# One pool of eight PSUM banks, a planned order that knows TensorE's tiling mode, and bank counts raised by VectorE's last instruction

## The diff under test

All eight banks form one pool. A half unit of scores takes any aligned pair of banks, with at most three of the four pairs with scores at a time; other steps, the global output sum among them, take single banks, those whose neighbour is taken first. The bank's previous user decides what TensorE waits for: an exponential's count or the bank's free count. When both halves of a unit are written, one ScalarE instruction may take both (it reads four banks). The planner tracks TensorE's tiling mode (row groups, column groups, whole array), charges 0.11 us for a change of it, and gives a bonus to steps that stay in the mode. Its step times, its weights of urgency (PULL) and its knobs are all replaced, so the order of the lists differs throughout. VectorE's steps raise a bank's count from their last instruction instead of waiting for it and raising the count by a separate one. The table keep and its load are gone (no instruction used it but an unused branch). The tables for blocks of one tile are general code; all blocks still have two tiles.

```diff
...
+KNOBS = {"half1": 2530, "half0": 4064, "whole": 0.09, "look": 0.02, "merge": 0.81, "stay": 779}
...
+    "unitg": (-6497.6, -863.4, 260.4, 10002, 3481.2, 1277.9, 2162, -2843.8),
+    "unitl": (7402.2, 3095.8, 5394.3, 6409.6, 9247.5, 3752.3, -6195.1, -3051.6),
...
+NBANK = 8
+BLOCKS = [(0, 2), (2, 2), (4, 2), (6, 2), (8, 2), (10, 2), (12, 2), (14, 2)]
+NB = len(BLOCKS)
...
+SCORE_PAIRS = 3
...
+DRAIN = 0.11
...
+def modes(k):
+
+    if k[0] == "Q":
+        return (COLS, ROWS) if k[1] == L else (ROWS, ROWS)
+    return {"pv": (COLS, COLS), "fohT": (COLS, COLS), "fw1s": (ROWS, WHOLE), "fw2s": (WHOLE, ROWS)}.get(k[1], (WHOLE, WHOLE))
...
+class Banks:
+
+
+    def __init__(self):
+        self.at = [9.5] * 3 + [0.0] * (NBANK - 3)
+        self.held = [None] * NBANK
+        self.uses = [1] * 3 + [0] * (NBANK - 3)
+        self.gate = [("free", 1)] * 3 + [None] * (NBANK - 3)
+        self.oldest = list(range(NBANK))
+        self.scored = [0.0] * (NBANK // 2)
+
+    def when(self, n):
+
+        at = sorted(self.at[i] for i in range(NBANK) if self.held[i] is None)
+        return at[n - 1] if len(at) >= n else None
+
+    def pick(self, t, n):
+
+        fit = [i for i in self.oldest if self.held[i] is None and self.at[i] <= t + 1e-9]
+        fit = [i for i in fit if i ^ 1 not in fit] + [i for i in fit if i ^ 1 in fit]
+        return fit[:n]
+
+    def hold(self, i, who):
+        self.oldest.remove(i)
+        self.oldest.append(i)
+        self.held[i] = who
+
+    def pairs(self):
+
+        return sorted((max(self.at[2 * p], self.at[2 * p + 1]), p) for p in range(NBANK // 2)
+                      if self.held[2 * p] is None and self.held[2 * p + 1] is None)
+
+    def pairs_at(self, n):
+
+        at = self.pairs()
+        return max(at[n - 1][0], sorted(self.scored)[NBANK // 2 - SCORE_PAIRS + n - 1]) if len(at) >= n else UNKNOWN
...
             for q in [queue[0] for queue in queues if queue and queue[0] in q_ready]:
-                t = max(ready[q], half[0])
-                late = half[1] > max(t, free[PE]) + knobs["whole"]
+                t = max(ready[q], one)
+                late = two > max(t, free[PE]) + knobs["whole"]
                 options[PE].append((t, urgent[q] - knobs["half0"] * late, ("qk", *q[1:], 0)))
...
+        options[PE] = [(t, v + knobs["stay"] * (modes(k if k[0] == PE else ("Q", *k[1:5]))[0] == mode), k) for t, v, k in options[PE]]
...
-            if not h and half[1] <= t + knobs["whole"]:
-                t, h = max(t, half[1]), 2
-            free[PE] = clock.run(t, ops[q][1] if h == 2 else half_time(u))
+            if not h and two <= t + knobs["whole"]:
+                t, h = max(t, two), 2
+            free[PE] = clock.run(t + DRAIN * (modes(q)[0] != mode), steps.score[q][h < 2])
...
+            both = not h and len(exps) > 1 and exps[1][0] == u and exps[1][3] <= t and banks.pairs_at(2) <= t + knobs["merge"]
+            both = both and pairs[(*u, 0)][0] < pairs[(*u, 1)][0]
+            written += 1
+            free[ACT_E] = t + steps.power[("E", *u)][not both]
...
-        scores = ctx.enter_context(nc.psum_tensor("scores", [P, 2048], F32))
-        osum_g = ctx.enter_context(nc.psum_tensor("osum_g", [P, 512], F32))
-        misc = [ctx.enter_context(nc.psum_tensor(f"misc{i}", [P, 512], F32)) for i in range(NMISC)]
+        psum = ctx.enter_context(nc.psum_tensor("psum", [P, 512 * NBANK], F32))
...
+        def wait_gate(pe, i, gate):
+
+            if gate:
+                pe.wait_ge(exp_done if gate[0] == "exp" else bank_free[i], gate[1])
 
         def take(pe, step, j=0):
 
-            i, n = TAKE[(*step, j)]
-            if n:
-                pe.wait_ge(bank_free[i], n)
+            i, _, gate = TAKE[(*step, j)]
+            wait_gate(pe, i, gate)
...
+                if half == 2:
+                    at, far = PAIR[(*u, 0)][0], PAIR[(*u, 1)][0]
+                    src = bass.AP(psum, 1024 * at + lo, [[512 * NBANK, P], [1024 * (far - at), 2], [512, 2], [1, hi - lo]])
+                    d = prob[:, n % NP].rearrange("p (r m) q -> p r m q", r=2)[:, :, :, lo:hi]
+                else:
+                    at = PAIR[(*u, half)][0]
+                    src = psum[:, 1024 * at:1024 * at + 1024].rearrange("p (m q) -> p m q", m=2)[:, :, lo:hi]
+                    d = prob[:, n % NP, 2 * half:2 * half + 2, lo:hi]
+                act.activation(d, src, ACT.Exp, scale=float(HD) ** -0.5 * QSCALE ** -2).then_inc(exp_done, 1)
...
-                if n:
-                    pe.wait_ge(exp_done, 2 * n - (half == 0))
-                banded = a == L and b >= BANDED
-                if banded:
+                    pe.wait_ge(wf_in, 16 * 14)
+                at = []
+                for r in range(2):
+                    pair, gates = PAIR[(*u, r)] if half in (r, 2) else (0, ())
+                    at += [1024 * pair, 1024 * pair + 512]
+                    for i, gate in enumerate(gates):
+                        wait_gate(pe, 2 * pair + i, gate)
...
+                    pe.wait_ge(exp_done, EXP[(n, 1)])
...
-                o = bank(s)[:].rearrange("p (h c) -> p h c", c=2 * HD)
-                link(dve.reciprocal(rec[a][:].unsqueeze(2), o[:, :, HD:HD + 1]))
-                link(dve.tensor_tensor(on[a][:].rearrange("p i d -> p (i d)").rearrange("p (h d) -> p h d", d=HD), o[:, :, 0:HD],
-                                       rec[a][:].unsqueeze(2).broadcast_to([P, 2 * H, HD]), ALU.mult))
-                dve.sem_inc(free(s), 1)
-                dve.sem_inc(on_ready[a], 1)
+                    wait_full(dve, ("onT", a, b - 1))
+                o, r = bank(s)[:, 0:n * QB].rearrange("p (h c) -> p h c", c=2 * HD), rec[a][:, 0:n * H]
+                link(dve.reciprocal(r.unsqueeze(2), o[:, :, HD:HD + 1]))
+                dve.tensor_tensor(on[a][:, 0:n].rearrange("p i d -> p (i d)").rearrange("p (h d) -> p h d", d=HD), o[:, :, 0:HD],
+                                  r.unsqueeze(2).broadcast_to([P, n * H, HD]), ALU.mult).then_inc(free(s), 1)
...
+                old = Hn[:, b % 3, 0:n] if a == G else X1[:, tiles(b)]
+                dve.tensor_tensor(X1[:, tiles(b)], src, old, ALU.add).then_inc(free(s), 1)
...
```

More of the change, by code:

```diff
@@ L86, with first, count, units_of @@
 LANDED = 20.2
-BANDED = 0
 FILL = 0.14
+DRAIN = 0.11
+def first(b):
+    return BLOCKS[b][0]
+def count(b):
+    return BLOCKS[b][1]
+def units_of(a, b):
+    return [(g, u) for g in range(KVH) for u in range(len(groups_of(b)) if a == G else 1)]
+def groups_of(b):
+    t, n = BLOCKS[b]
+    size = 4 // n
+    alone = t % size if n == 1 else 0
+    rest = [list(range(k, min(k + size, t))) for k in range(alone, t, size)]
+    return [[t, t + 1] if n == 2 else [t, *range(alone)], *rest]
+def pieces(a, b, u):
+    t, n = BLOCKS[b]
+    if a == L:
+        before = [(t - 1, 0, WIN, 0)] if t else []
+        if n == 1:
+            return before + [(t, 0, P, WIN)]
+        return before + [(t, 0, P + WIN, WIN), (t + 1, P, P, P + 2 * WIN)]
+    keys = groups_of(b)[u]
+    if n == 1:
+        return [(k, 0, P, P * i) for i, k in enumerate(keys)]
+    if u == 0:
+        return [(t, 0, QB, 0), (t + 1, P, P, QB)]
+    return [(k, 0, QB, QB * i) for i, k in enumerate(keys)]
@@ L154, in attend @@
         for u in [(a, b, *u) for u in units_of(a, b)]:
[L155 to L158, removed]
+            ps = pieces(a, b, u[3])
+            wide = sum(w for _, _, w, _ in ps)
+            kept = g and not u[3]
+            waves = sum(max(w, 200 if len(ps) > 2 else 0) for _, _, w, _ in ps) if g and count(b) == 1 else wide
+            whole = 0.01 + waves / 2400 + (0 if g else 0.11 + 4 * wide / 2400)
+            part = whole if g else 0.12 + 3 * wide / 2400
+            self.score[("Q", *u)] = (whole, part)
+            self.power[("E", *u)] = (0.055 + 4 * wide * 0.000832, 0.055 + 2 * wide * 0.000832)
+            op(("Q", *u), whole, (SP, "qT", a, b), (SP, "kT", a, b), earliest=0 if g else LANDED)
+            op(("E", *u), 2 * self.power[("E", *u)][1], ("Q", *u))
             if kept:
[L160 to L163, removed]
+                op(("M", *u), (1.42, 0.8), ("E", *u))
+            op((PE, "pv", *u), 0.03 + 4 * max(wide, 130 * len(ps)) / 2400, ("M", *u) if kept else ("E", *u), (DVE, "proj", a, b),
+               *([(PE, "pv", a, b, 0, 0)] if u[2:] != (0, 0) else []),
+               bank=[((ACT_E, "oevac", a, b), 0)] if u[2:] == (0, 0) else ())
     def close(self, a, b):
@@ L308, in make_plan @@
     queues = [[("Q", a, b, *u) for b in range(NB) for u in units_of(a, b)] for a in (G, L)]
-    units, half, current, exps, q_ready = [], [0.0, 0.0], None, [], set()
-    bank_at, holder, oldest, used, take, frees = [9.5] * NMISC, [None] * NMISC, list(range(NMISC)), [1] * NMISC, {}, {}
-    clock = Clock()
+    units, current, exps, q_ready, written = [], None, [], set(), 0
+    banks, take, pairs, frees, clock, mode = Banks(), {}, {}, {}, Clock(), WHOLE
     def release(k):
@@ L326, in finish @@
         for i, off in frees.pop(k, []):
```

(120 more changed lines are left out.)

564 lines of the change are left out of this document (273 added, 291 removed).

## What the kernel has to compute

```python
def global_latent_attn(x, ...):                    # local: same with window 32
    q, k = rope(q, BASE_G), rope(k, BASE_G)
    q, k = qk_norm(q), qk_norm(k)
    i = jnp.arange(x.shape[1])
    causal = i[:, None] >= i[None, :]
    return merge_heads(sdpa(q, k, v, causal)) @ wo
...
    x = x + global_latent_attn(rmsnorm(x, norm1_w), ...)
    x = x + local_gqa_attn(rmsnorm(x, norm2_w), ...)
...
    shared_out = silu(h @ sw1.T) @ sw2.T
    top_idx = argmax(softmax(h @ router_w.T))
    h1 = silu(einsum('btd,efd->ebtf', h, ew1))
    eo = einsum('ebtf,edf->ebtd', h1, ew2)
    routed_out = einsum('ebtd,bte->btd', eo, gate)
...
x = x + layernorm(attn(layernorm(x)))
x = x + layernorm(ffn(layernorm(x)))
```

## Where the time went without the edit

| | |
|---|---|
| time, median of 3 | 519.28 us (518.03 to 521.01) |
| span of the profiled execution | 518.7 us |
| TensorE matmul busy | 463.5 us, 89% |
| VectorE busy | 350.7 us, 68% |
| ScalarE busy | 343.3 us, 66% |
| GpSimd busy | 197.7 us, 38% |
| exponentials of scores (L853) | 352, 308.5 us |

### One profiled run, no edit

One profiled execution on the slowest core, in us unless ns is written; L12 is line 12 of the kernel. 1 busy time (PEld: TensorE's weight loads), 2 busy tenths in 40 slices (PEclk: granted clock), 3 DMA queues, 4 the chain that ended last, 5 costly groups with the idle time before them and its releaser, 6 DMA issues.

```text
span 518.7 us, 16217 instructions
## 1 busy us (share of the span) xinstructions
PE 463.5 (89%) x6353; PEld 249.4 (48%) x6353; DVE 350.7 (68%) x944; ACT 343.3 (66%) x442; POOL 197.7 (38%) x482
## 2 busy tenths in 40 slices
PE   0336888999799999999999999999999999899998
PEld 0213444455354545444454445356435445665665
DVE  1799998688875688667527383766974366782466
ACT  0143786869678888888788998886888777204010
POOL 4468564868831356325103151520530012050101
PEclk9999899999799999999999999999999999999999
DMA  7411404311040001100200002030020000001000
GB/s 208 124 42 42 88 8 83 43 43 44 1 83 3 6 7 44 43 6 8 42 3 3 6 13 37 2 54 3 2 48 8 3 6 7 3 20 33 2 1 10
DMA packets 47674, 15.97 MB, mean 31 GB/s; under 512 B 40552, under 2 KB 46960, under 8 KB 47600
## 3 DMA queue, kind: packets, MB, share of 16 engines
q1 hardware_dynamic: 44032, 12.10, 11.9%
q10 hardware_dynamic: 3568, 2.84, 1.9%
HBM read 4.31 MB, written 1.05 MB: 10 GB/s over the span
## 4 chain that ended last, share of the span: by engine, by line
PE 55%; DVE 24%; POOL 9%; issue 6%; ACT 3%; DMA 1%; SPq 1%; DVEq 0%; POOLq 0%; ACTq 0%
PE osum_g L1014 15%; PE scores L980 11%; PE misc L1124 5%; PE scores L989 5%; PE scores L974 4%; PE misc L1113 4%; PE misc L1014 3%; ACT prob L853 3%; DVE early L1253 2%; DVE early L1249 1%; DVE early L1447 1%; PE misc L949 1%; PE misc L1031 1%; DVE qe_g L1345 1%; PE misc L1086 1%
## 5 line engine op out<-in xcount | busy, mean ns | idle before, releaser
L853 ACT ACTIVATE prob<-scores 128x1024 f32<-128x1024 f32 (+3 forms) x352 | 308.5, 930 | 94.2 <-PE scores L980 92.9
L1014 PE MATMUL osum_g<-prob,V 128*32 128x256 f32 (+1 forms) x2304 | 149.7, 382 | 3.7 <-POOL prob L794 3.6
L980 PE MATMUL scores<-qT,kT 32*128 32x256 f16 (+3 forms) x1520 | 113.0, 256 | 19.5 <-DMA qT<-qe_g 11.5
L1014 PEld LDWEIGHTS osum_g<-prob,V 128*32 128x32 f32 x2304 | 62.6, 111 | 57.2 <-issue 30.7
L980 PEld LDWEIGHTS scores<-qT,kT 32*128 32x128 f16 x1520 | 39.0, 92 | 102.3 <-issue 86.3
L794 POOL TENSOR_SCALAR_AFFINE_SELECT prob<-prob 128x512 f32<-128x512 f32 x64 | 42.8, 686 | 71.7 <-ACT prob L853 71.4
L989 PE MATMUL scores<-band,identb 128*128 128x320 bf16 x309 | 45.4, 299 | 0.0
L989 PEld LDWEIGHTS scores<-band,identb 128*128 128x128 bf16 x309 | 29.8, 98 | 11.3 <-issue 0.2
L1486 DVE TENSOR_TENSOR early<-misc,oh 128x512 f32<-128x512 f32 x32 | 22.0, 688 | 17.4 <-PE misc L1124 15.9
L811 POOL TENSOR_SCALAR frs<-fmv 128x1 f32<-128x1 f32 x16 | 3.2, 202 | 78.4 <-DVE fmv L1502 78.1
L1124 PE MATMUL misc<-t2T,h1p 128*128 128x512 f16 x128 | 30.4, 380 | 1.4 <-DVE h1p L1479 1.4
(11 more groups left out here) (215 smaller groups left out, 656.7 us busy)
## 6 DMA issues: line engine op xcount, KB each, us to landing
X<-in_L_attn_hidden_dram SPq DMA_DIRECT2D x8, 128.0 KB, 4.5
early<-in_L_ffn_expert_w_dram ACTq DMA_DIRECT2D x1, 1024.0 KB, 7.6
out_dram<-X SPq DMA_DIRECT2D x16, 64.0 KB, 1.5
rope<-in_rope_dram SPq DMA_DIRECT2D x1, 256.0 KB, 3.6
early<-in_L_ffn_shared_w_dram ACTq DMA_DIRECT2D x2, 128.0 KB, 8.8
qT<-qe_l SPq DMA_TRANSPOSE x16, 2.5
keep<-in_keep_dram ACTq DMA_DIRECT2D x1, 160.0 KB, 3.0
kT<-ke_g SPq DMA_TRANSPOSE x8, 2.8
```

The source lines that it names most:

```text
L853: act.activation(prob[:, n % NP, 2 * half:2 * half + 2, lo:hi], src, ACT.Exp, scale=float(HD) ** -0.5 * QSCALE ** -2).then_inc(exp_done, 1)
L980: ins = pe.matmul(scores[:, 512 * m + c:512 * m + c + w], kT[a][rows, t % kept[a], g, :], query_rows(a, b, g, rows, q, w), start=(not band ...
L1014: ins = pe.matmul(o[32 * m:32 * m + 32, at + q:at + q + w], V[a][:, t % kept[a], V_AT[g]:V_AT[g] + 32], prob[:, n % NP, m, c:c + w], start ...
```

## Measured

New time over old: 0.9495, so faster.

The changed kernel takes 492.8 us (491.7 to 493.16), the kernel before 518.65 us on the same chip: ratio 0.9495, 95% interval 0.9466 to 0.9523, about 26 us less. The forecast was 497 us, within 481 to 514.

What follows compares the result with a forecast made beforehand. TensorE was taken to bound the kernel between start-up and tail, busy 59.14 of 60 us in 280-340 us. The terms -22 - 4 - 3 - 1 + 8 gave -22 us, 519.3 to 497 us, range 481 to 514.

Steps and rivals of the forecast that it cites:

- 22 us less TensorE time in whole score units: Score units on TensorE: three pairs of banks and the penalty for halves make roughly 60% of halved units whole, 72 x 0.31.
- 4 us by fewer mode changes: TensorE changes between scores, 128*32 products and full-size work some 240 times in 170 us; the staying bonus removes part, 4 us.
- 3 us by fewer waits for exponentials: Waits of scores for the exponentials, 6.4 us in all, lose perhaps 3 us.
- 1 us by handing banks on: In the tail, handing banks on from VectorE's last instruction takes about 1 us off.
- 8 us that ScalarE and the shared banks would take back: ScalarE, at 54.01 of 60 us, can be compressed little, and shared banks may delay other steps: 8 us back.
- half units cost TensorE time, and that it bounds the kernel while attention runs: Between start-up and tail TensorE bounds, busy 59.14 of 60 us; a half unit holds it 0.32 us, a whole 0.33.
- each unit in two halves costs 0.31 us more than a whole one: Score units on TensorE: any unit in two halves costs about 0.31 us more than one issued whole.
- some 120: Units taken as halved in the kernel before, scaled from timeline counts to 144 global and 32 local units.
- 72 forecast: Score units expected to become whole, roughly 60% of the halved ones, at 0.31 us each.
- the way to a slower kernel: Scores hold banks front and feed-forward steps need, or a longer tail, and ScalarE's gaps eat the gain: about 525 us.
- merged exponentials help slightly: On ScalarE, merged exponentials were expected to help only slightly; no size of their own was given.

## Afterwards

### Why the prediction was right, and which of its steps missed

The forecast was 497 us by 22 us less TensorE time in whole score units, 4 us by fewer mode changes, 3 us by fewer waits for exponentials, 1 us by handing banks on, less 8 us that ScalarE and the shared banks would take back. The kernel took 492.8 us, about 26 us less than before. The total held, in part by luck, since terms were missed in both directions.

The main cause of the gain is TensorE time that the order of its steps no longer wastes, about 19 of the 26 us, and most of that in score units. TensorE writes the scores of a unit whole or in two halves. In the kernel before, 94 of 176 units had their two halves apart, with another step of TensorE between them; in the changed kernel, 40. With 54 units of the changed kernel set apart again, everything else in place, it took 513.7 us, 19.2 us more, and TensorE's busy time rose by 17.8 us. A unit apart costs about 0.31 us: 1.01 instead of 0.70 us for the unit with the step between. A smaller part is V products that follow each other directly, 35 times against 14 before: a pair holds TensorE 1.65 us where two single ones hold it 2.00 us, and setting the units apart also broke up 13 such pairs. The other cause is the handing-on of banks, 7.1 us: VectorE's last instruction raises the bank's count itself, where VectorE used to wait for its end and raise the count separately.

- That half units cost TensorE time, and that it bounds the kernel while attention runs: held. TensorE's busy time fell by 28.6 us (463.5 to 434.9), the score products alone by 21.2 us (113.0 to 91.8). That the span fell by 28.7 us, almost the same, is chance in part: 5.6 us of the busy time were filler matmuls, which only fill gaps.
- That each unit in two halves costs 0.31 us more than a whole one: wrong as stated. It holds only where the halves are apart. With all 92 whole units of the changed kernel split into adjacent halves the time rose by only 4.0 us, and a global unit split so still held TensorE 0.33 us where the halves ran side by side. Runs of eight score matmuls in the timeline had been read as whole units, about 20 of them in 170 us, yet the lists of the kernel before have 19 whole global units in the entire kernel; most of those runs were adjacent halves. So 155 units were in halves, not some 120. The number of units made whole came out (71 more, 72 forecast), and the term of 22 us was near the measured 19 by luck, since 54 units fewer were apart, each of which costs what was assumed for every half, and part of the 19 us is V products. What should have been counted, in the lists, is whether the two halves of a unit stand next to each other.
- That fewer changes of mode bring 4 us more on their own: the size is plausible, but it was not measured by itself. The changes fell from 528 to 424, and setting 54 units apart brought back 53 of them, so half of this lies within the 19 us. What staying in a mode saves depends on the step. For V products it shows: with 21 more pairs in a row they took 5.8 us less of TensorE (173.4 to 167.6). The two further changes around a score half that was set apart cost nothing beyond the half's own 0.32 us. A local unit in two halves took 1.28 us and whole 0.92 us, but 0.24 of these 0.36 us are its key products apart, and only 0.12 us are left for two further changes.
- That handing banks on brings about 1 us: seven times too small. Undoing it in the changed kernel cost 7.1 us, and doing it alone in the kernel before saved 7.1 us. The estimate had looked only at what TensorE waits for, and had read a row of the kernel before, two waits of a transpose for VectorE's queue, 3.0 us together, as waits of the tail; in the timeline they stand at 51 and 117 us, 2.67 and 0.31 us long. What it missed is that VectorE loses time itself: with the wait for its own end two masks and the way to the next step took 2.73 us, without it 2.27 us. With the handing-on undone, the profiled execution was 8.6 us longer, about 5.7 us of it while attention ran and 2.9 us in the tail. That it adds up because VectorE stands in the chains between blocks is the likely reading, not shown.
- That waits of scores for exponentials fall by 3 us: wrong. They rose from 6.4 to 9.2 us, and V products wait 4.8 us for exponentials where they waited 0.2, while ScalarE is now busy 53.99 of 60 us in 100-160 us, against 45.20 before. This is part of what the 8 us taken back stood for. The other part is one that the forecast had excluded, and had named only as the way to a slower kernel: the tail after the last exponential grew from 43 to 52 us, with the feed-forward products of two blocks in it instead of one.
- That merged exponentials help slightly: none was merged, 352 exponentials in both kernels.

The two edits in place, units set apart and handing-on undone, sum to 26.3 us (19.2 and 7.1), against 26 us measured. Each is uncertain by 2 or 3 us, so the account closes within that, and this does not prove that the rest of the order is neutral: the tail is about 9 us longer, and how much the part before it gained by leaving work to the tail was not measured. With the urgencies of before in the changed kernel, and only 11 units apart, the one execution measured took 539.4 us: TensorE waited 15.7 us for the next block's norm and 14.8 us for exponentials. With pool and handing-on but the old urgencies and knobs and two pairs it was 0.3% above the kernel before. So few units apart are not enough by themselves. That the pool and the third pair give the room, and that only an order whose urgencies suit it makes use of it, is the likely reading. How much of the 19 us needs the third pair, and how much the new urgencies could do in the old banks, was not separated: every other setting makes the planner produce another order altogether.

### What to carry to other kernels

On an engine that is full, count what order wastes. In this kernel a product that fills half of the array's row groups cost nothing extra where the other half followed at once (0.33 us together), and its whole length, 0.31 us, where another step stood between. When an engine signals at the end of a step, let the last instruction raise the count that others wait for, and look for its worth on the engine that signals as well as on those that wait. A planned order should be tested by edits that keep the order (split in place, move one step), since a new plan changes everything at once.

### What the runs showed of the hardware

Two halves of a score unit, each four matmuls of 32x256 on two row groups, took 0.33 us together when adjacent, the time of eight matmuls issued as one whole, and 0.32 us each when apart. A V product of 16 matmuls in column groups held TensorE 1.00 us between other steps, and two in a row 1.65 us. Successive VectorE instructions overlap at their ends when none waits for the one ahead: two 128x2048 masks took 2.35 us where two with a wait between took 2.59 us. With such waits at the end of ten of its steps VectorE's busy time in the changed kernel was 350.7 us, without them 342.8 us. I had not expected a wait on an engine's own end to add up to 7 us in 500.
